# The order of one queue's loads in an attention pipeline woven into two recurrences

## The chip, the cores and the metric

The kernel runs on one core of one Trainium2 chip. The metric is the device time of one execution in microseconds (us). Before the change it was 2088.56 us, the median of 3 runs (2085.63 to 2091.11).

## The reference, cut to what matters

```python
# x: [4, 256, 256]; cond: [4, 256]; float32 throughout
q, p = cond, cond                                   # recurrence 1, 256 steps, a fourth-order step each
for t in range(256):
    q, p = rk4_step(q, p, x[:, t], coupling, bias)   # 4 x (tanh(q) @ coupling.T) a step
    trace[:, t] = q
# attention over the trace: 16 heads of 128, causal, T = 256
Q, K, V = (trace @ w + b for w, b in ((w_q, b_q), (w_k, b_k), (w_v, b_v)))
x = x + softmax(causal(Q @ K.T / sqrt(128))) @ V @ w_o + b_o
h = cond                                            # recurrence 2, 256 steps of a GRU fed by x
for t in range(256):
    h = gru(x[:, t], h, W_ih, W_hh, b_ih, b_hh)
    y[:, t] = h
# feed-forward over the 1024 rows of y: RMS norm, router over 32 experts, top 4, capacity 128,
# and a shared expert of width 704
out = x + y + moe(norm(y))
```

## The kernel before, in words

The two recurrences are chains of small steps, and the attention between them is causal. So the kernel runs all three at once in `pipeline`. Its clock is the stage number `k`, 1320 stages in all, with four stages (`s` = 0 to 3) for each step `u` of the first recurrence. In every stage of the first 1024, PE multiplies the coupling matrix (L264, `couple`), DVE forms the next argument (L577, `argument`), and ACT takes its tanh (L508). This ring of three engines is the chain of the first recurrence. The GRU follows 73 steps behind in the same stages; its matmuls are at L277.

The attention goes by blocks of 32 time steps and, in a block, by the 16 heads: 128 items, numbered `G`. Item `G` starts at stage 134 + 8 G (`BASE`, `PER`), and `head_of(k, r)` names the item that is `r` stages old at stage `k`. About four items are in flight. Each engine takes the pieces in the order in which the stages are written out, so one late piece holds everything behind it. What an item does on PE, by its age `r`:

- r = 0: the query product (L294), which waits for the item's weights `wbuf[G % 2]`
- r = 1: the key product (L325); r = 4: the value product (L333, semaphore `v_mm`); r = 4 and 5: the scores
- r = 11: transpose of the probabilities; r = 16 and 17: probabilities times values (L311), which waits for `v_in[G % 2]`, the item's value rows in `V`
- r = 23: a transpose; r = 29: the output product (L374, semaphore `out_mm`), which waits for `wo[G % 2]`

At r = 6 ACT copies the value product into `vrow[G % 2]` (L474, semaphore `v_sb`).

All loads of the pipeline are issued by SP, in order, in one loop over the items. `wbuf`, `wo` and `vrow` have two buffers each. The weights of item G + 2 overwrite those of item G, so they wait for `v_mm` of item G (L245). The output weights of item G overwrite those of item G - 2, so they wait for that item's output product (L241), which comes at age 13 of item G. The value rows of item G are four small copies from `vrow` into `V` and wait for `v_sb` (L250). In the loop the output weights stand first, then the weights of item G + 2, then the value rows.

After the pipeline the expert layers run in `moe`, in a block of their own.

Of the kernel before, what the change touches and what calls it, by code (L numbers as in the profile page):

```python
# [48 lines left out]
class Memory:  # L49
# [4 lines left out]
    def sem(self, name):  # L54
        return self.ctx.enter_context(self.nc.semaphore(name))
# [145 lines left out]
def pipeline(nc, m, a):  # L201
# [7 lines left out]
    q_mm, k_mm, v_mm, s_mm, pt_mm, av_mm, avt_mm, out_mm, gi_mm = (  # L209
        sem(n) for n in ("q_mm", "k_mm", "v_mm", "s_mm", "pt_mm", "av_mm", "avt_mm", "out_mm", "gi_mm"))  # L210
# [5 lines left out]
    wo_loaded = [sem(f"wo_loaded{i}") for i in range(2)]  # L216
# [16 lines left out]
    with nc.Block() as block:  # L233

        @block.sync
        def _(sp):
            for G in range(last_head):
                g, par, j = G % NH, G % 2, by_block(G)
                cols = slice(TW * j, TW * j + TW)
                if G >= 2:  # L240
                    sp.wait_ge(out_mm, G - 1)  # L241
                sp.dma_start(m.wo[par][:], a["wo"][:, g, :]).then_inc(wo_loaded[par], 16)
                if G + 2 < last_head:
                    nxt = (G + 2) % NH
                    sp.wait_ge(v_mm, G + 1)  # L245
                    sp.dma_start(m.wbuf[par][:].rearrange("p c k n -> p (c k n)"),
                                 a["wqkv"][nxt:nxt + 1, :, :].rearrange("o p n -> p (o n)")).then_inc(m.w_loaded[par], 16)
                if G == 0:
                    sp.wait_ge(m.x_zeroed, 16 * 4)
                sp.wait_ge(v_sb, G + 1)  # L250
                at = TW * j % P
                for b in range(B):
                    sp.dma_start(m.V[at:at + TW, g, TW * j // P, b, :], m.vrow[par][TW * b:TW * b + TW, :]
                                 ).then_inc(v_in[par], 16)

        @block.tensor
        def _(pe):
# [1050 lines left out]
def program(nc, a, out):  # L1308
    xbuf = nc.dram_tensor("x_exchange", (E * CAP + N * TOPK, D), F32, kind="Internal").ap()
    ybuf = nc.dram_tensor("y_exchange", (E * CAP, D), F32, kind="Internal").ap()  # L1310
    with ExitStack() as ctx:
        m = Memory(nc, ctx)
        allocate_shared(m)
        with ExitStack() as m.ctx:
            allocate_pipeline(m)
            setup(nc, m, a, xbuf)
            pipeline(nc, m, a)
        m.ctx = ctx
        allocate_moe(m)
        moe(nc, m, a, xbuf, ybuf, out)  # L1320
# [13 lines left out]
```

## Time and profile before

| | before |
|---|---|
| median of 3 runs | 2088.56 us |
| the profiled execution's own time | 2097.69 us |
| its span | 2096.0 us |
| mean granted TensorE clock | 0.784 |
| PE busy | 1588.7 us (76%) |
| DVE busy | 1188.9 us (57%) |
| ACT busy | 713.2 us (34%) |
| POOL busy | 562.6 us (27%) |
| attention in flight | about 146 to 1755 us |

The span runs from the first to the last instruction on the core. Busy times are sums of instruction times, engine by engine. Matmuls overlap in the pipeline of PE, so a busy PE is not PE at its peak. The granted clock is 1 at 2.4 GHz and 0.5 at 1.2 GHz; a mean between them tells how the time was divided.

### The profile page before, as it was taken

What the parts mean: (1) busy time and instruction counts of PE and PEld (TensorE: products, weight loads), DVE (VectorE), ACT (ScalarE), POOL (GpSimd) and SP (SyncE); (2) the same over time, 40 slices, a digit from 0 to 9 for tenths busy, and PEclk for the clock granted to TensorE, in tenths of its full rate; (3) what the DMA queues carried; (4) which work ended last, traced back from release to release, by engine and by line L of the source; (5) the groups of instructions that cost most, each with busy time, mean ns of one, the idle gap of its engine ahead of it and who ended that gap; (6) DMA issues with size and microseconds to landing.
All of it is one profiled execution on the core that took longest, in us unless ns stands there. A gap on an engine that the chain in (4) does not pass through costs nothing. (4 is left out here: it accounts for less than half of the span.)

```text
span 2096.0 us, 67139 instructions
## 1 busy us (share of the span) xinstructions
PE 1588.7 (76%) x22706; PEld 1294.7 (62%) x22706; DVE 1188.9 (57%) x9218; ACT 713.2 (34%) x3852; POOL 562.6 (27%) x2385
## 2 busy tenths in 40 slices
PE   2347777788878787887888888888877877769890
PEld 1236666677767676676767666676766667735550
DVE  7986666676667667765666566666521223453333
ACT  2333333444444344443333343343322222121230
POOL 4443333333333333322332232233200000014005
PEclk9997555887878888887778787777777776569995
DMA  4001211111112112111111111111111110022683
GB/s 155 1 10 36 57 47 49 57 52 55 50 56 58 48 48 59 50 45 48 48 47 48 47 48 47 48 47 48 48 46 47 46 47 9 3 79 72 209 248 109
DMA packets 86382, 124.33 MB, mean 59 GB/s; under 512 B 16608, under 2 KB 59424, under 8 KB 85408
## 3 DMA queue, kind: packets, MB, share of 16 engines
q1 hardware_dynamic: 82976, 111.74, 17.8%
q0 software_dynamic: 3072, 8.39, 1.3%
q8 instruction: 179, 2.93, 0.6%
q14 instruction: 155, 1.27, 0.2%
HBM read 98.05 MB, written 13.63 MB: 53 GB/s over the span
## 5 line engine op out<-in xcount | busy, mean ns | idle before, releaser
L508 ACT ACTIVATE T<-U 128x8 f16<-128x8 f32 x1024 | 214.1, 209 | 677.3 <-DVE U L577 676.8
L264 PE MATMUL bank<-T,C_hi 128*128 128x4 f16 (+1 forms) x4096 | 287.0, 180 | 134.9 <-ACT T L508 132.6
L264 PEld LDWEIGHTS bank<-T,C_hi 128*128 128x128 f16 x4096 | 222.7, 108 | 226.9 <-ACT T L508 164.3
L277 PE MATMUL bank<-h_hi,Whh_lo 128*128 128x64 f16 (+1 forms) x3072 | 301.9, 206 | 23.5 <-DVE h_hi L663 23.5
L277 PE MATMUL bank<-h_hi,Whh_hi 128*128 128x64 f16 (+1 forms) x3072 | 305.6, 208 | 0.0
L294 PE MATMUL bank<-qT,wbuf 128*128 128x128 f32 x512 | 112.8, 354 | 227.7 <-DMA wbuf<-in_wqkv 222.0
L277 PEld LDWEIGHTS bank<-h_hi,Whh_lo 128*128 128x128 bf16 x3072 | 247.2, 110 | 28.9 <-DVE h_hi L663 28.1
L277 PEld LDWEIGHTS bank<-h_hi,Whh_hi 128*128 128x128 f16 x3072 | 252.4, 110 | 1.4
L294 PEld LDWEIGHTS bank<-qT,wbuf 128*128 128x128 f32 x512 | 83.4, 232 | 241.1 <-DMA wbuf<-in_wqkv 234.8
L277 PE MATMUL bank<-h_lo,Whh_hi 128*128 128x64 bf16 (+1 forms) x3072 | 205.2, 207 | 1.8 <-DVE h_lo L687 1.7
L577 DVE SCALAR_TENSOR_TENSOR U<-bank,pair 128x8 f32<-128x8 f32 x256 | 41.9, 164 | 288.6 <-PE bank L264 287.7
L519 ACT ACTIVATE T<-U 128x8 f32<-128x8 f32 x1024 | 197.0, 192 | 0.0
L542 POOL TENSOR_TENSOR ring<-ring 128x8 f32<-128x8 f32 x256 | 52.1, 204 | 429.4 <-DVE ring L670 429.4
L577 DVE SCALAR_TENSOR_TENSOR U<-bank,U 128x8 f32<-128x8 f32 x768 | 126.0, 164 | 65.3 <-PE bank L264 51.3
L277 PEld LDWEIGHTS bank<-h_lo,Whh_hi 128*128 128x128 f16 x3072 | 154.8, 111 | 4.3 <-DVE h_lo L687 3.1
L577 DVE SCALAR_TENSOR_TENSOR U<-pair 128x16 f32<-128x16 f32 x768 | 134.5, 175 | 20.5
L325 PE MATMUL bank<-qT,wbuf 128*128 128x128 f32 x512 | 146.1, 437 | 0.0
L311 PE MATMUL bank<-V,probT 128*32 128x128 f32 (+3 forms) x1536 | 113.5, 380 | 41.4 <-issue 39.5
L585 DVE SCALAR_TENSOR_TENSOR t<-U 128x8 f32<-128x8 f32 x768 | 132.2, 172 | 18.3 <-DVE U L577 0.6
L589 DVE SCALAR_TENSOR_TENSOR pair<-t,U 128x16 f32<-128x16 f32 x768 | 132.7, 173 | 0.1
L462 ACT ACTIVATE qnew<-bank,bqkv 128x128 f32<-128x128 f32 x128 | 47.1, 368 | 250.6 <-PE bank L294 250.5
L534 POOL TENSOR_TENSOR left<-T 128x32 f32<-128x32 f32 x257 | 66.4, 258 | 224.6 <-ACT T L519 215.7
(199 smaller groups left out, 3741.2 us busy)
## 6 DMA issues: line engine op xcount, KB each, us to landing
wbuf<-in_wqkv SPq DMA_DIRECT2D x128, 384.0 KB, 3.4
wo<-in_wo SPq DMA_DIRECT2D x128, 128.0 KB, 2.2
wgu<-in_wgu SPq DMA_DIRECT2D x32, 352.0 KB, 4.0
V<-vrow SPq DMA_DIRECT2D x512, 16.0 KB, 2.3
wdn<-in_wdn SPq DMA_DIRECT2D x32, 176.0 KB
x_exchange<-V SPq DMA_DIRECT2D x4, 1024.0 KB, 13.4
xe<-x_exchange SPq DMA_DIRECT2D x32, 128.0 KB, 2.8
y_exchange<-y SPq DMA_DIRECT2D x32, 128.0 KB, 3.7
```

Of the source, the lines that this page charges most:

```text
L264: last = mm(copies[:, :, B * mo:B * mo + B], w[:, k, P * mo:P * mo + P], x[:, B * k:B * k + B].unsqueeze(1).broadcast_to((P, r, B)), start ...
L277: last = mm(copies[:, :, at + B * mo:at + B * mo + B], w[:, k, D * g + P * mo:D * g + P * mo + P], x[:, B * k:B * k + B].unsqueeze(1).broa ...
L294: last = mm(psA[:, 0:ROWS], m.wbuf[G % 2][:, 0, h, :], m.qT[j % 2][:, h, :, :], start=(h == 0), stop=(h == DH - 1))
L311: last = mm(psD[part, 0:HD], m.probT[0:n, c, part], m.V[0:n, G % NH, c, b, :], start=(c == 0), stop=(P * c + n == width(G)), skip_group_ch ...
L325: last = mm(k_bank, m.wbuf[G % 2][:, 1, h, :], m.qT[j % 2][:, h, :, :], start=(h == 0), stop=(h == DH - 1), skip_group_check=True)
L508: f(m.T16[u % 2][:, SLOT[s], :], m.U[:, s, 0, :], ACT.Tanh).then_inc(t16_ready, 1)
L519: full = f(m.T32[u % 2][:, SLOT[s], :], m.U[:, s, 0, :], ACT.Tanh)
L534: tt(m.left[:], m.T32[(u + 1) % 2][:], m.T16[(u + 1) % 2][:], ALU.subtract).then_inc(left_ready, 1)
L542: tt(now[:, SUM0, :], now[:, DRIVE, :], now[:, STATE, :], ALU.add).then_inc(sums, 1)
L577: return stt(out=out, in0=in0, scalar=scalar, in1=in1, op0=ALU.mult, op1=ALU.add)
L585: return step(stt(out=m.t1[:, 0, :], in0=V, scalar=-1.0 / 3.0, in1=V, op0=ALU.mult, op1=ALU.mult))
L589: return step(stt(out=m.t2[:], in0=m.t1[:], scalar=1.0, in1=both(V), op0=ALU.add, op1=ALU.mult))
```

## The change

In the body of SP's loop the output weights and their wait move from the first place to the last. Nothing else is touched: the same transfers of the same sizes, the same semaphores and counts.

```diff
             for G in range(last_head):
                 g, par, j = G % NH, G % 2, by_block(G)
                 cols = slice(TW * j, TW * j + TW)
-                if G >= 2:
-                    sp.wait_ge(out_mm, G - 1)
-                sp.dma_start(m.wo[par][:], a["wo"][:, g, :]).then_inc(wo_loaded[par], 16)
                 if G + 2 < last_head:
                     nxt = (G + 2) % NH
                     sp.wait_ge(v_mm, G + 1)
                     sp.dma_start(m.wbuf[par][:]...)          # weights of item G + 2
                 if G == 0:
                     sp.wait_ge(m.x_zeroed, 16 * 4)
                 sp.wait_ge(v_sb, G + 1)
                 at = TW * j % P
                 for b in range(B):
                     sp.dma_start(m.V[at:at + TW, g, TW * j // P, b, :], m.vrow[par][TW * b:TW * b + TW, :]
                                  ).then_inc(v_in[par], 16)
+
+                if G >= 2:
+                    sp.wait_ge(out_mm, G - 1)
+                sp.dma_start(m.wo[par][:], a["wo"][:, g, :]).then_inc(wo_loaded[par], 16)
```

## Rows read from the trace of the kernel before

**Rows 1.** Waits of the engines, whole span: waiter <- releaser: us in total, times, longest

```profile
DVE U L577 <- PE bank L264: 339.0, 245, 4.3
PE bank L294 <- DMA wbuf<-in_wqkv: 222.0, 117, 4.0
DVE gru L730 <- PE bank L277: 128.4, 70, 5.8
PE bank L311 <- issue: 39.5, 62, 3.4
```

**Rows 2.** Waits of SP's queue, whole span, same columns

```profile
SPq L242 <- PE bank L374: 1137.0, 126, 18.3
SPq L246 <- PE bank L333: 145.2, 2, 140.3
```

**Rows 3.** Timeline 877 to 905: start, us, engine, instruction [idle before <- releaser]

```profile
880.45 0.71 PE L294 MATMUL bank<-qT,wbuf 128*128 128x128 f32 x4 [1.50 <-DMA wbuf<-in_wqkv]
...
886.69 0.85 PE L333 MATMUL bank<-wbuf,qT 128*128 128x128 f32 x4
...
887.98 0.69 PE L374 MATMUL bank<-atT,wo 128*128 128x128 f32 x4
...
888.70 0.33 SPq L242 DMA_DIRECT2D wo<-in_wo  x1
888.88 0.27 ACT L474 ACTIVATE vrow<-bank 128x128 f32<-128x128 f32 x1
...
899.62 0.33 SPq L242 DMA_DIRECT2D wo<-in_wo  x1
...
900.00 0.43 SPq L246 DMA_DIRECT2D wbuf<-in_wqkv  x1
...
900.48 2.42 SPq L253 DMA_DIRECT2D V<-vrow  x4
...
901.99 0.21 ACT L508 ACTIVATE T<-U 128x8 f16<-128x8 f32 x1
...
903.41 0.71 PE L294 MATMUL bank<-qT,wbuf 128*128 128x128 f32 x4 [1.74 <-DMA wbuf<-in_wqkv]
...
904.61 0.66 PE L311 MATMUL bank<-V,probT 128*32 128x128 f32 x8 [0.48 <-issue]
905.19 0.27 PE L264 MATMUL bank<-T,C_hi 128*128 128x4 f16 x4
```

**Rows 4.** DMA issues of the page: KB each, median us from issue to landing

```profile
wbuf<-in_wqkv SPq DMA_DIRECT2D x128, 384.0 KB, 3.4
wo<-in_wo SPq DMA_DIRECT2D x128, 128.0 KB, 2.2
V<-vrow SPq DMA_DIRECT2D x512, 16.0 KB, 2.3
```

**Rows 5.** Windows: us, busy PE, PEld, DVE, ACT, POOL (instructions); PEclk, DMA share, GB/s

```profile
519.00:705.00 186.00, 150.48 (x2613) 129.41 (x2610) 129.01 (x1132) 78.68 (x456) 62.28 (x289) 0.83 0.19 54
...
891.00:1104.00 213.00, 174.18 (x2875) 147.77 (x2872) 130.53 (x1132) 81.70 (x469) 62.51 (x288) 0.78 0.16 48
...
20.00:146.00 126.00, 40.64 (x760) 30.20 (x760) 113.77 (x841) 38.82 (x253) 60.19 (x285) 1.00 0.04 14
```

**Rows 6.** Timeline: neighbouring GRU matmuls before and after the wait at 903

```profile
899.90 0.19 PE L277 MATMUL bank<-h_hi,Whh_lo 128*128 128x64 f16 x1
...
899.93 0.19 PE L277 MATMUL bank<-h_hi,Whh_hi 128*128 128x64 f16 x1
...
906.55 0.24 PE L277 MATMUL bank<-h_hi,Whh_lo 128*128 128x64 f16 x1
...
906.60 0.24 PE L277 MATMUL bank<-h_hi,Whh_hi 128*128 128x64 f16 x1
```

**Rows 7.** Timeline 1619 to 1634, only the GRU and attention left

```profile
1620.05 0.71 PE L294 MATMUL bank<-qT,wbuf 128*128 128x128 f32 x4 [2.38 <-DMA wbuf<-in_wqkv]
...
1623.61 0.26 PE L277 MATMUL bank<-h_hi,Whh_lo 128*128 128x64 f16 x1
...
1630.12 0.30 PE L366 MATMUL bank<-ident,av 128*128 128x128 f32 x1
...
1631.16 0.17 DVE L663 SCALAR_TENSOR_TENSOR h_hi<-gru 128x8 f16<-128x8 f32 x1
...
1632.69 0.71 PE L294 MATMUL bank<-qT,wbuf 128*128 128x128 f32 x4 [2.27 <-DMA wbuf<-in_wqkv]
```

## The prediction

> **What bounds the kernel now.** I read the waits of the engines first, then the waits of SP's queue, then one item of the attention in the timeline, and last the windows with the granted clock.
>
> The waits [rows 1] name one late transfer. PE stood 222.0 us in 117 waits before the query product, for `wbuf`, which is 1.9 us a time. Another 39.5 us (62 waits) stand before the probability times value product at L311. The profile puts them down to "issue", so their releaser has to be found in the timeline. DVE in turn waited 339.0 us for PE's coupling products at L264, more than the two together (261.5), and 128.4 us for GRU matmuls. So PE is what the ring of the first recurrence waits for.
>
> The queue's waits say why the weights are late [rows 2]: SP stood 1137.0 us in 126 waits for the output product, in front of L242, and after the first two items it never stood at L246, the weights' own wait. When SP comes to the weights, `v_mm` has long been given.
>
> The timeline [rows 3] shows it for the item whose query product starts at 880.45, item 63. Its value product is done at 886.69 + 0.85 = 887.5 and its `vrow` at 888.88 + 0.27 = 889.15. SP is by then in the wait for an output product and issues `wo` at 899.62, the weights of item 65 at 900.00, and the four value copies from 900.48 to 902.90. The weights need 3.4 us to land [rows 4]: 900.00 + 3.4 = 903.4, and PE starts item 65's query product at 903.41, after 1.74 us idle. The last value copy is issued about 902.3, lands 2.3 us later [rows 4] at 904.6, and PE starts L311 at 904.61, after 0.48 us idle. Both waits end with a landing that the order of the queue sets.
>
> Does the idle time reach the end of the kernel? ACT has the next argument's tanh done at 901.99 + 0.21 = 902.20, and PE gives it its coupling product at 905.19, 2.99 us late [rows 3]. Of that, 1.74 + 0.48 = 2.22 us are the two waits; the rest is query and value work. Even without them PE would be 0.77 us late here. So the whole wait is on the path. In the last window, with the first recurrence over, it is the same [rows 7]: the hidden state is ready at 1631.16 + 0.17 = 1631.33, when PE has idled since 1630.42. After the query product PE has work of 1623.61 - 1620.05 = 3.56 us before the next gates, so without the wait they would start at 1630.42 + 3.56 = 1633.98, still later than the state. There too PE is last, and all 2.27 us count.
>
> **The change, part by part.** *The weights of item G + 2* now stand behind `v_mm` of item G, and behind the previous turn's output weights. In the example the wait that released the previous turn's `wo` ended with the output product at 887.98 + 0.69, and SP issued it at 888.70 [rows 3]. So the weights go out at about 888.70 + 0.38 = 889.1 instead of 900.00, 10.9 us sooner, against a wait of 1.74 us and a longest one of 4.0 us [rows 1]. If the items become 3 us shorter, 8 us or so of that lead stay. Nearly all 222.0 us go. SP's issue time per turn stays 0.33 + 0.43 + 2.42 us of an item of 12 us. Term: -222.0, bounds -200 (a stray late landing in each block, the first items as now) and -222.
>
> *The value rows* go out when `vrow` is there: about 889.6 to 892.0 in the example, landed by 894.3, needed at 904.6 less 2.2. Which part of the 39.5 us at L311 are late landings the profile doesn't say; the others may be a buffer or a key product's copy. Bounds 0 and -39.5. I take -30, since the one I could follow ends on its landing to 0.01 us.
>
> *The output weights* wait for the same event as before (899.62 in the example) and are used 16 stages later, about 20 us, against 2.2 us to land [rows 4]. They now leave SP behind the value copies, which by then are long out. What is queued behind their wait is the next turn's `v_mm` wait, which in the example came 1.2 us earlier (887.5 against 888.70), so this wait costs the weights 1.6 us of a lead of 12.5. Cost 0; if that cover went, it would be at most 1.6 us an item and the wait would be back as it was.
>
> *What is late next.* A stretch without an idle PE leaves less room for DVE. While nothing but the first recurrence ran, DVE was busy 113.77 of 126 us, 90% [rows 5]. With all three parts it has 129.01 us of work in 16 items, 8.1 us each; at 90% that is an item of 9.0 us. The item is now 186 / 16 = 11.6 us, and without 252 / 128 = 2.0 us of waits 9.6. So DVE's floor is 0.6 us away: close enough that chance collisions of DVE and ACT work with the ring come back. I take +15 us, bounds 0 and +50.
>
> *The clock.* The granted clock is 0.83 in one window and 0.78 in a later one [rows 5], that is, TensorE is at 1.2 GHz for 34% and 44% of the time. At 2.4 GHz neighbouring GRU matmuls start 30 ns apart, at 1.2 GHz 50 ns [rows 6]; the drop lies just behind the wait at 903. In the later window 44% of 213 is 94 us at the lower level, with PE busy 174.18 / 213 = 82% of it: 77 us, which at the upper level would be 77 x 30 / 50 = 46, so 31 us less. The earlier window gives 34% x 186 x 0.81 = 51, so 20 us less. Eight windows of such kind, four of each, hold 4 x 31 + 4 x 20 = 204 us; DVE's floor lets at most 0.6 x 64 = 38 of the first 80 through, which leaves 162. How much comes back depends on how far the clock rises when PE no longer stands. Bounds: 0 and -162. PE is closest to bound in the last four windows, and I take half of their 124 us, and 8 from the first four: -70.
>
> The Trainium skill, "TensorE: Matmul & The Clock Gate", section "HAM oscillation — how this bites in real kernels", puts such drops down to DMA waits between bursts of matmuls. By that rule the clock would come back wholly once the waits go, and the clock term would be its full bound.
>
> Sum: 222 + 30 + 70 - 15 = 307 us, out of 2097.7 for the profiled execution, gives 1790.7. That execution lies 9.1 us over the median of the runs (2088.56), so the prediction is 1782 us, a ratio of 0.853. With the terms' middling errors its own range is 1735 to 1830.
>
> **The rivals.**
>
> *The clock stays where it is.* For it: the clock fell and rose in blocks where waits were short too, and a denser PE may only swap one pattern for another. Against: the mean is lowest where the waits are longest. Then the 70 us don't come: 1852.
>
> *The clock comes back wholly.* The section named above says so. For it: the work at L277, L294 and L325 closes up when the wait goes. Against: the coupling products between are small. Then the clock term is 162 instead of 70: 1690.
>
> *DVE or ACT becomes the bound at once.* They use PE's wait to catch up; if half of the removed time comes back as their lateness, with no clock gain, it is 2097.7 - 126 - 9.1 = 1963. Against: 339.0 us of DVE's own time went to waiting for PE [rows 1], more than is removed.
>
> *The clock falls instead, and the kernel is slower.* The place is PE in the eight windows. If the new rhythm held TensorE at 1.2 GHz, the 56% of 213 us now at 2.4 GHz, 98 us of busy PE, would take 98 x 50 / 30 = 163, 65 us more in each later window; the earlier ones with 66% x 186 x 0.81 = 99 the same. Eight of them are 520 us against 237 gained: 2088.6 - 237 + 520 = 2372. It decides from where the mean clock of these windows is under about 0.66 (237 / 520 = 46% of the time at the upper level gone). For it: the level is set by something that the order of loads doesn't control. Against: less idle time on PE at the waits.
>
> *The change doesn't do what it says.* The turn before could hold the weights back as long as now, if its output product came as late as this turn's. Rows 3 speak against it: 888.7 against 899.6. Then no change: 2089.
>
> **How the numbers follow.** The forecast 0.53; clock as now 0.20; clock wholly back 0.15; DVE or ACT bound 0.07; slower by the clock 0.03; no change 0.02. The predicted time is the likeliest case's. The range of 8 in 10 runs from 1695 to 1865: it takes the forecast and the case of an unchanged clock whole, and the upper half of the fully returned clock. It leaves out the others. About 0.3% (6 us) is what a measurement of this kernel can tell from no change. Faster than that: 0.53 + 0.20 + 0.15 + 0.07 = 0.95. Within: 0.02. Slower: 0.03.
>
> **What would show each step.** In the waits of the changed kernel the row of L294 for `wbuf` is gone or under 20 us, and that of L311 under 15. In the queue's waits SP stands for the value product and for `vrow` as well as for the output product. In the timeline the weights' issue stands some 10 us ahead of their use. DVE's row for L264 falls from 339 to about 100. Items of the attention take 9.5 to 10 us in the first half and 10 to 11 in the second. The mean clock is 0.84 or more. The part after the attention is unchanged. I am wrong if a new releaser stands before L294, if PE stands as long at another line, or if the clock of the windows is lower than before.

## The result, and the profile after

The changed kernel takes 1553.07 us (median of 4 runs, 1551.0 to 1563.88) against 2089.84 us for the kernel before (median of 4, the three runs of before and one more). The ratio is 0.744, with a 95% interval from 0.741 to 0.748: 537 us less. The forecast was 1782 us, with a range down to 1695, and so took the gain to be hardly more than half of what it is.

The page of the changed kernel, engines and the 40 slices:

```profile
span 1551.6 us, 67139 instructions
...
PE 1300.2 (84%) x22706; PEld 1053.9 (68%) x22706; DVE 1158.4 (75%) x9218; ACT 696.4 (45%) x3852; POOL 562.5 (36%) x2385
...
PE   2234877799999999999999999999999877798960
...
DVE  7998888899989989998998999898333443523323
...
PEclk9999799999999999999999999999999655899985
```

The instructions are the same in number. PE's own busy time fell by 288 us (from 1588.7), which no edit of SP's queue does directly: these are the same 22706 matmuls, and the clock is higher. The mean granted clock rose from 0.784 to 0.941, and PEclk has a 9 in nearly every slice of the attention.

The waits of the engines, the rows that answer to [rows 1]:

```profile
DVE gru L731 <- PE bank L278: 86.1, 69, 1.9
...
DVE U L578 <- PE bank L265: 17.1, 29, 0.9
```

DVE's wait for the coupling product fell from 339.0 to 17.1 us. The rows of PE for `wbuf` (222.0 us) and of "issue" before the probability product (39.5 us) are gone altogether. SP's queue, against [rows 2]:

```profile
SPq L255 <- PE bank L375: 583.5, 126, 8.2
SPq L243 <- PE bank L334: 150.3, 3, 140.8
```

SP still waits mostly for the output product, in 126 turns as before, but nothing urgent stands behind that wait. The prediction's sign that SP would then stand for the value product and for `vrow` too did not come: it stood three times for the value product, once at the start for 140.8 of the 150.3 us, and three times for `vrow`, 3.3 us in all. The timeline of one item, against [rows 3]:

```profile
688.75 0.69 PE L334 MATMUL bank<-wbuf,qT 128*128 128x128 f32 x4
...
690.15 0.69 PE L375 MATMUL bank<-atT,wo 128*128 128x128 f32 x4
...
690.77 0.27 ACT L475 ACTIVATE vrow<-bank 128x128 f32<-128x128 f32 x1
...
690.88 0.33 SPq L255 DMA_DIRECT2D wo<-in_wo  x1
...
691.25 0.43 SPq L243 DMA_DIRECT2D wbuf<-in_wqkv  x1
...
691.73 2.82 SPq L250 DMA_DIRECT2D V<-vrow  x4
...
692.77 0.69 PE L295 MATMUL bank<-qT,wbuf 128*128 128x128 f32 x4
...
693.39 0.43 PE L312 MATMUL bank<-V,probT 128*32 128x128 f32 x8
```

The loads issued at 691.25 and 691.73 are not for the products at 692.77 and 693.39, but for those an item later, 701.19 and 701.81. Item starts (L295) stand at 676.83 and, 16 items on, at 811.85: 8.44 us an item, where the same block took 13.25 us (893.22 to 1105.16 in the trace of before). The windows, against [rows 5], of the blocks that answer to 519 to 705 and 891 to 1104, and of the last block:

```profile
409.00:543.00 134.00, 127.70 (x2610) 108.58 (x2607) 124.30 (x1131) 75.50 (x454) 62.41 (x288) 1.00 0.26 75
...
677.00:812.00 135.00, 133.14 (x2856) 114.91 (x2856) 125.36 (x1130) 79.74 (x470) 62.28 (x289) 1.00 0.26 75
...
1082.00:1190.00 108.00, 108.00 (x2029) 91.26 (x2027) 39.48 (x242) 46.93 (x200) 0.00 (x0) 1.00 0.29 85
```

The clock is 1.00 in all three. PE does in 133 us what took it 174, and DVE is now 93% busy (124.30 of 134).

### The profile page after: what moved, and what is told of

Read it like the earlier page. It is cut to its first block and busy times, and to the rows that moved or that the text cites. A ratio compares the mean times of both kernels' runs of the same rounds, so it can differ in the third digit from the quotient of the medians.

```text
span 1551.6 us, 67139 instructions
## 1 busy us (share of the span) xinstructions
PE 1300.2 (84%) x22706; PEld 1053.9 (68%) x22706; DVE 1158.4 (75%) x9218; ACT 696.4 (45%) x3852; POOL 562.5 (36%) x2385
## 3 DMA queue, kind: packets, MB, share of 16 engines
q0 software_dynamic: 3072, 8.39, 1.7%
## 5 line engine op out<-in xcount | busy, mean ns | idle before, releaser
L265 PEld LDWEIGHTS bank<-T,C_hi 128*128 128x128 f16 x4096 | 188.7, 99 | 237.8 <-ACT T L509 191.7
L278 PE MATMUL bank<-h_hi,Whh_lo 128*128 128x64 f16 (+1 forms) x3072 | 252.3, 189 | 23.9 <-DVE h_hi L664 23.9
L278 PE MATMUL bank<-h_hi,Whh_hi 128*128 128x64 f16 (+1 forms) x3072 | 252.7, 189 | 0.0
L278 PEld LDWEIGHTS bank<-h_hi,Whh_lo 128*128 128x128 bf16 x3072 | 204.1, 98 | 29.2 <-DVE h_hi L664 29.1
L278 PEld LDWEIGHTS bank<-h_hi,Whh_hi 128*128 128x128 f16 x3072 | 205.5, 98 | 0.4
L558 POOL TENSOR_TENSOR S<-pair,U 128x16 f32<-128x16 f32 x256 | 57.5, 225 | 181.5 <-DVE U L578 181.5
L731 DVE SCALAR_TENSOR_TENSOR gru<-gate,bank 128x8 f32<-128x8 f32 x256 | 40.3, 158 | 96.8 <-PE bank L278 86.1
L326 PE MATMUL bank<-qT,wbuf 128*128 128x128 f32 x512 | 91.7, 303 | 0.0
L334 PE MATMUL bank<-wbuf,qT 128*128 128x128 f32 x512 | 89.1, 298 | 0.0
L295 PE MATMUL bank<-qT,wbuf 128*128 128x128 f32 x512 | 89.1, 298 | 0.0
L375 PE MATMUL bank<-atT,wo 128*128 128x128 f32 x512 | 88.9, 296 | 0.0
```

Source lines behind the costliest of these rows:

```text
L265: last = mm(copies[:, :, B * mo:B * mo + B], w[:, k, P * mo:P * mo + P], x[:, B * k:B * k + B].unsqueeze(1).broadcast_to((P, r, B)), start ...
L278: last = mm(copies[:, :, at + B * mo:at + B * mo + B], w[:, k, D * g + P * mo:D * g + P * mo + P], x[:, B * k:B * k + B].unsqueeze(1).broa ...
L295: last = mm(psA[:, 0:ROWS], m.wbuf[G % 2][:, 0, h, :], m.qT[j % 2][:, h, :, :], start=(h == 0), stop=(h == DH - 1))
L326: last = mm(k_bank, m.wbuf[G % 2][:, 1, h, :], m.qT[j % 2][:, h, :, :], start=(h == 0), stop=(h == DH - 1), skip_group_check=True)
L334: last = mm(psA[:, 2 * ROWS:2 * ROWS + HD], m.qT[j % 2][:, h, :, :], m.wbuf[G % 2][:, 2, h, :], start=(h == 0), stop=(h == DH - 1))
L375: last = mm(psE[:, ROWS * mo:ROWS * mo + ROWS], m.wo[G % 2][:, P * mo:P * mo + P], m.atT[:], start=(G % NH == 0 and mo == 0), stop=(G % NH ...
```

## The experiments

Two questions were open: how the 537 us divide between the waits and the clock, and what bounds the changed kernel. Each timed run stands beside runs of the kernel before on the same chip.

**PE works through the wait.** To the kernel before:

```diff
-                    pe.wait_ge(m.w_loaded[G % 2], 16 * (G // 2 + 1))
                     if G:
                         pe.wait_ge(v_sb, G)
+                    for _ in range(24):
+                        mm(psA[:, ROWS:2 * ROWS], m.ident16[:], m.ident16[:], start=True, stop=True, ...)
+                    pe.wait_ge(m.w_loaded[G % 2], 16 * (G // 2 + 1))
```

> The kernel before, with 24 matmuls of 128 columns whose product nobody reads on PE ahead of each wait for the head weights: PE works instead of standing, but the weights land as late as before. Theory A (the waits cost twice: by their own length, and because TensorE stands and the clock is then granted at 1.2 GHz): mean clock of the attention windows over 0.92, an attention item takes 8.4 + 2.2 = 10.6 us instead of 11.6 to 13.2, time 1780 to 1880 us. Theory B (the clock is a by-product worth at most 70 us, and the rest of the 537 us comes from the earlier landing itself): the time is over 2000 us whatever the clock does. If the filler costs more than it gives, over 2090.

Measured: 1954.32 us, ratio 0.935 (0.930 to 0.940), mean clock 0.92. 3072 matmuls were added to PE and the kernel became 140 us faster. So with PE working where it had stood the clock rose, and that is worth at least 140 us with every load as late behind the output product as before. But 1954 fits neither theory: it is above A's 1880 and under B's 2000. It leaves 401 us to the changed kernel, more than the 261.5 us of PE's waits. The trace says where they are: first its waits (columns as in [rows 1]), then one item in the timeline, then the window of the attention (columns as in [rows 5]).

```profile
DVE U L579 <- PE bank L264: 310.2, 149, 4.5
...
PE bank L313 <- issue: 78.4, 82, 2.8
...
PE bank L296 <- DMA wbuf<-in_wqkv: 72.5, 85, 2.6
```

```profile
1104.77 0.43 SPq L246 DMA_DIRECT2D wbuf<-in_wqkv  x1
1105.25 2.42 SPq L253 DMA_DIRECT2D V<-vrow  x4
...
1106.33 1.35 PEld L293 LDWEIGHTS bank<-ident 128*128 128x128 bf16 x24
...
1108.67 0.71 PE L296 MATMUL bank<-qT,wbuf 128*128 128x128 f32 x4 [0.82 <-DMA wbuf<-in_wqkv]
...
1110.62 0.43 PE L313 MATMUL bank<-V,probT 128*32 128x128 f32 x8 [1.24 <-issue]
```

```profile
149.00:1580.00 1431.00, 1232.86 (x22478) 1052.72 (x22476) 911.28 (x7767) 588.72 (x3319) 432.16 (x2000) 0.95 0.19 55
```

The filler takes 1.35 us in this item, which times 128 is 173 us. With 72.5 and 78.4 us still idle that is 324 us in which PE had nothing useful to do, 62 us more than in the kernel before, though no load was made later. The landings are fixed in time behind the output product, and faster matmuls only reach the wait sooner. The idle time before L311 doubled, from 39.5 to 78.4 us. That was a new theory, C: a path of fixed length, from the output product over SP's issues to the landing of the value rows, runs beside three stages of PE's work, and the item takes whichever is longer.

The traces let one measure it. Cut each item in two: the path's stages, from the end of an output product to the start of the next product at L311, and the rest, from there to the end of the next output product. Over 124 items the path's stages take 5.19 us in the mean of the kernel before, 4.54 at the shortest; with the filler 5.50 and 4.54. So the added matmuls leave the shortest case as it is, which is what a fixed path does, and the filler itself costs 38 us in these stages. The rest fell from 7.28 to 5.80 us, 183 us in all.

**Only the head weights early** (order: head weights, output weights with their wait, value rows):

```diff
                     sp.dma_start(m.wbuf[par][:]...)
+                if G >= 2:
+                    sp.wait_ge(out_mm, G - 1)
+                sp.dma_start(m.wo[par][:]...)
...
                     sp.dma_start(m.V[...], m.vrow...)
-                if G >= 2:
-                    sp.wait_ge(out_mm, G - 1)
-                sp.dma_start(m.wo[par][:]...)
```

> The changed kernel, but with the output weights and their wait second: head weights, output weights, value rows. Only the head weights come early. Theory A: no wait at the query product is left, but the last value copy is issued 0.38 + 2.4 us after the output product and lands 2.3 us later, 5.1 us in all against three stages (3.1 us) and the query product (0.4), so PE stands some 1.6 us an item before the probability times value product, and the clock stays below 1: 1760 to 2050 us. Theory B (the head weights alone were what was late, the value rows a trifle of 30 us): within 40 us of the changed kernel's 1553.

Measured: 1956.34 us, ratio 0.933 (0.928 to 0.937), clock 0.825: inside theory A's range. Its waits, and one item:

```profile
DVE U L578 <- PE bank L265: 239.1, 227, 3.1
...
PE bank L312 <- issue: 219.4, 125, 3.6
```

```profile
850.08 0.69 PE L295 MATMUL bank<-qT,wbuf 128*128 128x128 f32 x4
...
853.10 0.66 PE L312 MATMUL bank<-V,probT 128*32 128x128 f32 x8 [2.33 <-issue]
```

The wait for the weights is gone, and the wait for the value rows has grown from 39.5 us in 62 waits to 219.4 us in 125. The late value rows had stood in the shadow of the late weights.

**Only the value rows early** (order: value rows, output weights with their wait, head weights).

```diff
-                if G + 2 < last_head:
-                    nxt = (G + 2) % NH
-                    sp.wait_ge(v_mm, G + 1)
-                    sp.dma_start(m.wbuf[par][:]...)
...
                 sp.dma_start(m.wo[par][:]...)
+                if G + 2 < last_head:
+                    nxt = (G + 2) % NH
+                    sp.wait_ge(v_mm, G + 1)
+                    sp.dma_start(m.wbuf[par][:]...)
```

> Value rows, output weights, head weights: only the value rows come early, the head weights leave as late as in the kernel before. Theory A: the wait for the weights stays as it was (200 to 230 us in all), that at L311 is gone, and the clock stays under 0.85: 2020 to 2090 us. Theory B says the same here; if the time falls below 1950, the value rows were worth far more than the 39.5 us of their row.

Measured: 2012.64 us, ratio 0.962 (0.958 to 0.967), clock 0.805: 7 us under theory A's range. No wait of PE is left before the probability times value product, and the wait for the weights is about what it was:

```profile
PE bank L295 <- DMA wbuf<-in_wqkv: 215.6, 117, 3.5
```

So the weights alone give 138 us, the value rows alone 82, and both 537. Once the weights are early, the value rows are worth 1956 - 1553 = 403 us, and once the rows are early, the weights are worth 460.

**A low clock without a late load.** To the changed kernel:

```diff
-WIDE, COUPLE_WIDE, REST_WIDE = 16, 16, 32
+WIDE, COUPLE_WIDE, REST_WIDE = 1, 1, 1
```

> The changed kernel with the repeated columns taken out (WIDE, COUPLE_WIDE, REST_WIDE = 1): the GRU and coupling matmuls work on 4 columns and not on 64, results unchanged. No load is late. Theory A: with TensorE less active the clock falls (below 0.8), and although PE has less to do, every matmul of the attention takes up to twice as long; an item of 9 to 10.5 us, time 1600 to 1800. Theory B (the clock is cheap once nothing is waited for): 1553 or less, since columns are saved.

Measured: 1776.47 us, ratio 0.848 (0.844 to 0.852), clock 0.687: theory A's range. In the window of the fifth block (columns as in [rows 5]):

```profile
763.00:940.00 177.00, 175.99 (x2867) 145.41 (x2865) 128.84 (x1132) 81.50 (x470) 62.64 (x288) 0.53 0.19 56
```

PE is busy 99% of the window and its clock is 0.53, nearly all of it at 1.2 GHz. The changed kernel, in which most matmuls of the recurrences have 64 columns and not 4, was as busy at 1.00. PE waits for no load of the attention, and the kernel is 223 us slower than with the repeated columns, though its matmuls have less to do. So the low clock costs at least 223 us here.

**Half the columns.** The same constants at 8, 8, 16.

```diff
-WIDE, COUPLE_WIDE, REST_WIDE = 16, 16, 32
+WIDE, COUPLE_WIDE, REST_WIDE = 8, 8, 16
```

> The changed kernel with half of the repeated columns (WIDE 8, COUPLE_WIDE 8, REST_WIDE 16), results unchanged. If the clock stays at 2.4 GHz and PE is near its bound in blocks 4 to 7 (133 of 135 us busy), 1500 to 1545 us, faster than the changed kernel. If the columns are what holds the clock up, as with one column (clock 0.53, 1776), 1600 to 1750.

Measured: 1574.67 us, ratio 0.753 (0.748 to 0.757), clock 0.905. That is between the two expectations and 22 us over the changed kernel's 1553, of which up to 9 may be the chip (the changed kernel took 1562 on another one, see below): the clock fell in part, to 0.91 from 700 to 812 us, and stayed at 1.00 from 1110 to 1210, in the last block.

**The weights held back, but less.** To the changed kernel: value rows first, then the weights held until the item's probabilities are copied (`pt_sb`), then the output weights.

```diff
-                if G + 2 < last_head:
-                    nxt = (G + 2) % NH
-                    sp.wait_ge(v_mm, G + 1)
-                    sp.dma_start(m.wbuf[par][:]...)
...
                     sp.dma_start(m.V[...], m.vrow...)
+                if G + 2 < last_head:
+                    nxt = (G + 2) % NH
+                    sp.wait_ge(pt_sb, G + 1)
+                    sp.dma_start(m.wbuf[par][:]...)
```

> The changed kernel with value rows first, then the head weights held until the item's probabilities are copied (pt_sb, age 12 in the first four blocks and 13 in the rest) and not only until v_mm, then the output weights. The weights then leave 3 to 4 stages ahead of their use and need 0.4 + 3.4 us. Theory C: with stages of 1.05 us hardly any wait in blocks 0 to 3 and 0.4 to 1.0 us in blocks 4 to 7, with the clock still over 0.9: 1560 to 1660 us. If even short waits bring the clock down as in the kernel before, an item of blocks 4 to 7 takes over 11 us: over 1720.

Measured: 1583.34 us, ratio 0.760 (0.755 to 0.765), clock 0.941: theory C's side.

```profile
DVE U L578 <- PE bank L265: 27.1, 50, 1.1
...
PE bank L295 <- DMA wbuf<-in_wqkv: 12.1, 27, 1.8
```

27 waits of 12.1 us in all leave the mean clock as high as in the changed kernel, 0.941. With the 117 waits of 222.0 us of the kernel before it was 0.784.

**One more issue on the path.** To the kernel before, an extra DMA of 1 KB whose data nobody reads:

```diff
                     sp.wait_ge(out_mm, G - 1)
+                    sp.dma_start(m.spare[:, 2 * G:2 * G + 2], a["couple"][:, 0, 0:2]).then_inc(spare_in, 16)
                 sp.dma_start(m.wo[par][:]...)
...
+            sp.wait_ge(spare_in, 16 * 126)                 # once, behind the loop
```

> The kernel before with one more DMA of 1 KB, whose data nobody reads, issued on SP between the wait for the output product and the output weights, in 126 of 128 turns. Its issue takes SP 0.33 to 0.6 us. Theory C (a path of fixed length from the output product over SP's issues to the landings sets the item): every item becomes longer by the issue, 40 to 75 us in all, 2130 to 2165, although PE gets no more work. If the path does not set the item, no change that can be measured (under 10 us).

Measured: 2167.48 us, ratio 1.036 (1.028 to 1.044): 59 to 91 us more on 2082, 75 in the middle of the interval. That is the upper edge of theory C's 40 to 75, and the median lies 2 us above its 2165. In its queue:

```profile
895.02 0.33 SPq L244 DMA_DIRECT2D spare<-in_couple  x1
895.39 0.43 SPq L245 DMA_DIRECT2D wo<-in_wo  x1
895.87 0.43 SPq L249 DMA_DIRECT2D wbuf<-in_wqkv  x1
```

The weights leave 0.85 us after the wait and not 0.38 (899.62 to 900.00, [rows 3]). 0.47 us in 126 turns are 59 us, the lower end of what was measured. The path's stages grew by as much: 5.67 us in the mean and 5.02 at the shortest, against 5.19 and 4.54. Where the remaining 16 us or so come from is not shown. A 1 KB DMA that moves nothing of use makes the kernel 3.6% slower because of where it is issued.

**More DVE work, after and before.** The same edit to both kernels:

```diff
                 base = stage1(u, v)
+                if 40 <= u < T:
+                    step(tt(m.spare[:], m.Wih[:, 0, 0:256], m.Wih[:, 0, 256:512], ALU.add))
```

> The changed kernel with one more DVE addition of 256 columns (about 0.33 us, result unused) in each step from 40 to 255, ahead of the argument of stage s = 1: 216 x 0.33 = 71 us of DVE work. If DVE's chain bounds the changed kernel, it costs 55 to 75 us (1608 to 1630); if PE with its repeated columns does, under 30.

> The same addition in the kernel before. Theory C (the loss is a path of fixed length, from the output product through SP's issues to the landing of the value rows, beside three stages of work; work inside those stages is free until they fill the path): about half of the additions, those of the steps in which the path runs, are absorbed, so it costs 20 to 45 us, clearly less than in the changed kernel. If the idle time of PE is a cost added to the work, it costs as much as in the changed kernel, 55 to 75 us.

Measured: 1621.72 us for the changed kernel (ratio to the kernel before 0.776, 0.772 to 0.780), 69 us more than 1553; and 2090.6 for the kernel before, ratio 1.002 (0.998 to 1.006). One instruction took longer than I had said:

```profile
L789 DVE TENSOR_TENSOR spare<-Wih x216: 412/416/421, 179.0 to 1140.7; 128x256 f32<-128x256 f32 x108
```

216 x 0.416 = 90 us of DVE work. The changed kernel pays 77% of it (67% against the 1562 us that it took on another chip, see below), so DVE's chain is its main bound while the first recurrence runs. The kernel before pays nothing that can be measured, where I had expected 20 to 45 us. One of an item's two additions falls into the path's stages, and these kept their length (5.18 us in the mean, 4.55 at the shortest, against 5.19 and 4.54), as theory C says. The other falls into the rest, which did not grow either (7.22 us against 7.28), and what absorbed it there is not shown. Theory C's direction held, its size did not.

**Two attempts at a better kernel**, beside the changed kernel on the same chip:

> The changed kernel as it is, on the chip of the three others: 1545 to 1565 us in every theory; it is there to be compared with.

Measured: 1561.67 us, ratio 0.748 (0.745 to 0.752), inside the expected 1545 to 1565.

```diff
-                wide = WIDE if heads else 1
+                wide = (WIDE if u < T else 4) if heads else 1
```

> The changed kernel with the GRU's repeated columns cut from 16 to 4 copies only after the first recurrence has ended (the last block and what follows it), where PE is busy all the time. With half the copies an item of the last block took 6.83 us instead of 7.22. Expected: 6.5 to 6.8 us an item and 6 to 12 us in all, 1541 to 1547, if the clock stays up there; 1560 or more if it falls.

Measured: 1551.76 us, ratio 0.745 (0.741 to 0.748), with the clock at 1.00 in the last block: 5 us over the expected range. The 16 items of that block took 7.22 us each in the trace of the changed kernel and 6.83 here, as the mean distance of the query products, which is 6 us. The medians differ by 10 us, but the intervals overlap: in the traces it is faster, in the times not clearly.

```diff
-                if done:                                   # DVE: h_lo = h - h_hi
+                if done and u > T:
...
+                if 0 <= u - 1 - LAG:
...
+                    tt(half(m.h_lo[:]), hidden(m, u - LAG), half(m.h_hi[:]), ALU.subtract).then_inc(h_lo_ready, 1)   # POOL
```

> The changed kernel with the subtraction that makes the GRU's h_lo (0.16 us of DVE a step) on POOL in the 183 steps in which both recurrences run. If DVE's instruction stream bounds the changed kernel, up to 183 x 0.16 = 29 us less: 1524 to 1545. If DVE had that time to spare, or if POOL gives h_lo too late to PE, 1550 to 1580.

Measured: 1570.58 us, ratio 0.753 (0.748 to 0.757): no gain, and in the range given for the case that POOL is late. What DVE no longer does, PE now waits for:

```profile
PEld bank L278 <- POOL h_lo L550: 22.1, 101, 0.8
```

## Why the prediction was right and wrong

*Which wait, and that it goes: right.* Both rows of PE are gone, and the releases come in the order that was worked out from one item. PE was last at both places, as the 0.77 us margin said, so the removed time reached the end.

*What the waits are worth: too small by 56 us.* The terms were 222 and 30 us, the idle time of PE. The path's stages fell by 308 us. What failed here is to price a path by the idle time that is left beside it: PE's own work filled more of the path at the lower clock than it does at the higher one. The landings come 3.8 and 5.0 us after the output product (899.6 to 903.4 and 904.6, [rows 3]); in the changed kernel PE needs only 692.77 - 690.84 = 1.93 us from there to the query product and 693.39 - 690.84 = 2.55 us to L312. The difference, 5.0 - 2.55 = 2.4 us, is what this item loses; in the mean of 124 items it is 5.19 - 2.71 = 2.48 us.

*The value rows: wrong in size.* The term was 30 us, out of a row of 39.5. That row held only what the weights' wait had not already covered: alone the late rows make 219.4 us of wait. As both were moved together, this did not fall on the whole change by itself, but it is the same mistake: a wait behind a longer wait shows only its excess.

*The clock: the step that failed most.* I bounded its term by 0 and -162 and took -70. The rest of the items, outside the path's stages, fell by 223 us, and most of that is shown to come with the higher clock: the filler alone, with every load still late, took 183 us off it. That the other 40 are clock too (0.95 over the attention with the filler, 0.99 in the changed kernel) is argued and not shown. The granted clock went to 1.00 in the windows, which was the rival with a chance of 0.15, and even that rival's 1690 was 137 us too high. Its price from matmul spacing was a little low (PE's work in the fifth block fell from 174 to 133 us, 41 where 31 were worked out), and I had cut the bound from 204 to 162 by a floor of DVE and halved most of what was left, without a row that called for half.

*DVE's floor: wrong.* It was taken as 90% of the time, 9.0 us an item, from a stretch in which DVE was 90% busy; the item now takes 8.4 with DVE 93% busy. A share read off a stretch is a limit only if nothing else could have taken part in it. The +15 us given back for collisions rested on that floor, and no row shows them. That DVE is next was right: the added instruction costs the changed kernel 69 us and the kernel before nothing.

*The output weights at no cost: right.* No row for them appears among the waits.

So the two traces lie 544 us apart, and the forecast had 307. Of the 237 us that it missed, 153 are the clock, 56 the waits and 15 the collisions; 14 lie ahead of the first and behind the last of the items counted. Of the signs that the prediction named, the two rows of PE and the mean clock came out. DVE's row for the coupling product fell to 17.1 us and not to about 100, the items took about 8.4 us and not 9.5 to 11, and SP hardly stood for the value product or for `vrow`.

The Trainium skill, "TensorE: Matmul & The Clock Gate", section "HAM oscillation — how this bites in real kernels", puts a falling clock down to DMA waits between bursts of matmuls. In the kernel that it describes these waits take about 3 to 5 us each; here they took 1.9 us in the mean and 4.0 at most. The trace agrees in direction: 0.784 to 0.92 when PE only works through the wait, and 1.00 in the windows when the wait is gone. It was on record as a reason for the rival that came nearest, and it was given too small a chance.

The account of the gain, by the two parts of the item (sums over 124 items for the path's stages and 123 for the rest, from the traces):

| | path's stages, us | rest, us |
|---|---|---|
| kernel before | 643 | 896 |
| filler: loads late, clock up | 681 | 713 |
| only the head weights early | 556 | 846 |
| only the value rows early | 597 | 859 |
| changed kernel with 4 columns: loads early, clock down | 349 | 885 |
| changed kernel | 336 | 673 |

The landings set the path's stages and the clock sets most of the rest, and the two add: 308 and 223 us. The filler's 140 us are less than 223 because it lengthens the path's stages by 38 us and leaves 40 us in the rest.

## What to carry to other kernels

A wait on a queue that is issued in order is a path of its own: add up event, issues and landing, and compare it with the work beside it at the clock that the kernel will have once the wait is gone, not with the idle time that is left today. Look behind a late transfer for the next one in the same queue, since its wait is in the shadow of the first; moving one of the two gave 138 or 82 us here, moving both 537. And price the clock's full return as a case of its own: in this kernel the clock of a stretch with waits went from 0.78 to 1.00 when they were gone. This is one kernel and no rule, as the one with 4 columns had no waits and 0.53.

## What the runs showed of the hardware

In the fifth block, with PE 99% busy in both kernels, the mean granted clock was 0.53 where all matmuls of the recurrences had 4 columns and 1.00 where most of them had 64. Issuing a DMA costs SP 0.33 us for 1 KB, and 2.42 us for four copies of 16 KB, so the four copies stretched the old path more than the 128 KB load's 0.33.
